# Attention denominators: two diagonal products on TensorE, or one VectorE operation

### What does this kernel compute?

```python
r, k, v = jnp.split(rkv, 3, axis=-1)
r = jax.nn.sigmoid(r)
k = jnp.exp(k)
kv = k * v
u = jnp.concatenate([kv, k], axis=-1)
nu = jnp.exp(jnp.concatenate([nu_log, nu_log]))
gamma = jnp.exp(nu_log + gamma_log) - 1.0
lam = jnp.exp(-nu)
...
_, y = jax.lax.associative_scan(combine, (a, u), axis=1)      # y[t] = lam * y[t-1] + u[t]
u1, u2 = jnp.split(y, 2, axis=-1)
x = (u1 + gamma * kv) / (u2 + gamma * k + 1e-06) * r
return jnp.einsum('blu,uh->blh', x, W_o) + b_o
```

### What does the change do?

`den_sum` leaves PE. On DVE a new `den_sum` forms u + (gamma - 1) * k in one operation on SBUF, ahead of `gate` in DVE's loop body; here `gamma` is the kernel's exp(nu_log + gamma_log), and `gamma_less` the reference's gamma. `denominator` reads its operand from `den_r` in SBUF and not from PSUM, and writes in place. The numerators stay on PE.

```diff
+                    step.mark(v.tensor_scalar(gamma_less[:, :], col_tmp[:, 1:2], -1.0, None, ALU.add))
...
             def keys(b):
...
-                    act.wait_ge(den_done, b - 1)
+                    act.wait_ge(den_summed, b - 1)
...
             def scan_k(b):
 
                 dve.wait_ge(ex_k_ready, b + 1)
+                return step.mark(v.tensor_tensor_scan(u_k[:, b % 2, :], lam_row[:, :], ex_k[:, b % 2, :], 0.0, ALU.mult, ALU.add))
+
+            def den_sum(b, scanned):
+
+                step.after(scanned)
                 if b >= 2:
-                    dve.wait_ge(den_done, b - 1)
-                v.tensor_tensor_scan(u_k[:, b % 2, :], lam_row[:, :], ex_k[:, b % 2, :], 0.0, ALU.mult, ALU.add).then_inc(u_k_ready, 1)
+                    dve.wait_ge(gate_ready, b - 1)
+                v.scalar_tensor_tensor(den_r[:, b % 2, :], ex_k[:, b % 2, :], gamma_less[:, :], u_k[:, b % 2, :], ALU.mult, ALU.add
+                                       ).then_inc(den_summed, 1)
...
             def denominator(b):
 
-                dve.wait_ge(den_done, b + 1)
+                dve.wait_ge(den_summed, b + 1)
                 dve.wait_ge(ex_ready, b + 1)
-                if b >= 2:
-                    dve.wait_ge(gate_ready, b - 1)
-                v.scalar_tensor_tensor(den_r[:, b % 2, :], den_ps[:, :], DEN_EPS, ex_r1[:, b % 2, :], ALU.add, ALU.mult
+                v.scalar_tensor_tensor(den_r[:, b % 2, :], den_r[:, b % 2, :], DEN_EPS, ex_r1[:, b % 2, :], ALU.add, ALU.mult
                                        ).then_inc(den_ready, 1)
...
                 if 2 <= i < B + 2:
-                    scan_k(i - 2)
+                    scanned = scan_k(i - 2)
                     product(i - 2)
+                    den_sum(i - 2, scanned)
...
-            def den_sum(b):
-
-                pe.wait_ge(u_k_ready, b + 1)
-                if b >= 1:
-                    pe.wait_ge(den_ready, b)
-                mm(den_ps[:, :], diag_gam[:, :], ex_k[:, b % 2, :], start=True, stop=False)
-                mm(den_ps[:, 1:L], diag_lam[:, :], u_k[:, b % 2, 0:L - 1], start=False, stop=True).then_inc(den_done, 1)
...
-                if 2 <= i < B + 2:
-                    den_sum(i - 2)
```

More of the change, by code:

```diff
@@ L169, in macaron @@
         gamma = sb("gamma", [P, 1])
+        gamma_less = sb("gamma_less", [P, 1])
         neg_br = sb("neg_br", [P, 1])
@@ L282, in macaron @@
         count2_ps = [a[:, TILES * E // 2:TILES * E // 2 + E] for a in rank2_ps]
-        r_ps, k_ps, v_ps, att_ps, den_ps, num_ps = up_ps[0], up_ps[1], ht_ps[0], ht_ps[1], tr[1], y_ps[1]
+        r_ps, k_ps, v_ps, att_ps, num_ps = up_ps[0], up_ps[1], ht_ps[0], ht_ps[1], y_ps[1]
         x_loaded = [sem(f"x_loaded{b}") for b in range(B)]
@@ L365, in macaron @@
         kv_ready = sem("kv_ready")
-        u_k_ready = sem("u_k_ready")
         u_kv_ready = sem("u_kv_ready")
-        den_done = sem("den_done")
+        den_summed = sem("den_summed")
         num_done = sem("num_done")
```

### What did one profiled run look like?

One profiled execution on the slowest core, in us unless ns is written; L12 is line 12 of the kernel. 1 busy time (PEld: TensorE's weight loads), 2 busy tenths in 40 slices (PEclk: granted clock), 3 DMA queues, 4 the chain that ended last, 5 costly groups with the idle time before them and its releaser, 6 DMA issues. The chain is left out here.

```text
span 286.8 us, 5689 instructions
## 1 busy us (share of the span) xinstructions
PE 246.0 (86%) x1349; PEld 184.3 (64%) x1349; DVE 195.1 (68%) x694; ACT 191.1 (67%) x499; POOL 153.5 (54%) x181
## 2 busy tenths in 40 slices
PE   3996037999999997599999999999866899999991
PEld 2996034699999994143544655656443699999990
DVE  3975895598777776335586996899985666665550
ACT  2459510698888886549277387575736798888870
POOL 8270005777777577777100005337575777666666
PEclk9999999999999999669999999999995999999998
DMA  6999501234454845212000000001123545411100
GB/s 189 238 341 222 89 0 26 49 87 96 96 111 84 97 113 115 57 48 57 22 1 0 2 1 31 30 25 41 41 86 114 163 135 145 138 56 49 47 21 8
DMA packets 27879, 23.49 MB, mean 82 GB/s; under 512 B 4538, under 2 KB 24137, under 8 KB 27848
## 3 DMA queue, kind: packets, MB, share of 16 engines
q1 hardware_dynamic: 23304, 13.86, 18.9%
q0 software_dynamic: 4544, 9.26, 14.5%
HBM read 13.18 MB, written 10.38 MB: 82 GB/s over the span
## 5 line engine op out<-in xcount | busy, mean ns | idle before, releaser
L510 POOL DMA_INDIRECT slot_scratch<-rows_mem,pos x32 | 33.0, 1030 | 59.8 <-ACT rows_mem L759 35.7
L1048 DVE TENSOR_TENSOR hid<-up_ps,silu 128x256 f32<-128x256 f32 x78 | 33.1, 425 | 36.2 <-ACT silu L616 35.3
L499 POOL DMA_INDIRECT gathered<-xn_scratch,src_tok x39 | 37.2, 955 | 35.5 <-DVE src_tok L1029 23.9
L1443 PEld LDWEIGHTS y_ps<-down_half,ht 128*128 128x128 f32 x312 | 46.2, 190 | 7.1 <-issue 1.2
L1443 PE MATMUL y_ps<-down_half,ht 128*128 x312 | 47.8, 276 | 0.2
L523 POOL DMA_INDIRECT out<-rows_mem,x_xn x36 | 35.4, 982 | 15.3 <-issue 12.9
L608 ACT ACTIVATE xt_hi<-tr,cols 128x128 fp32r<-128x128 f32 x78 | 28.6, 367 | 20.7 <-PE tr L1407 20.6
L1416 PE MATMUL up_ps<-up_hi,xt_hi 128*128 x78 | 38.5, 494 | 3.1 <-DVE xt_lo L1039 3.1
L515 POOL DMA_INDIRECT x_xn<-y_scratch,pos_i x32 | 31.3, 978 | 11.5 <-issue 9.4
L616 ACT ACTIVATE silu<-up_ps 128x256 f32<-128x256 f32 x78 | 29.9, 384 | 6.2 <-PE up_ps L1418 6.2
L1039 DVE SCALAR_TENSOR_TENSOR xt_lo<-tr,cols,xt_hi 128x128 fp32r<-128x128 f32 x78 | 27.1, 349 | 6.3 <-ACT xt_hi L608 6.3
(11 more groups left out here) (251 smaller groups left out, 543.7 us busy)
## 6 DMA issues: line engine op xcount, KB each, us to landing
x_xn<-slot_scratch SPq DMA_DIRECT2D x39, 72.0 KB, 1.9
y_scratch<-y_out SPq DMA_DIRECT2D x13, 201.0 KB, 3.3
xn_scratch<-rows_mem SPq DMA_DIRECT2D x8, 260.0 KB, 6.8
x_xn<-in_L_attn_inputs SPq DMA_DIRECT2D x8, 256.0 KB, 4.5
up_raw<-in_L_ffn_up_w SPq DMA_DIRECT2D x1, 2048.0 KB, 9.1
slot_scratch<-empty_row SPq DMA_DIRECT2D x9, 72.0 KB, 6.4
gathered<-xn_scratch,src_tok POOLq DMA_INDIRECT x39, 3.3
out<-rows_mem,x_xn POOLq DMA_INDIRECT x36
```

Source lines behind the costliest of these rows:

```text
L499: pool.indirect_dma_start(gathered[:, j % GATHER_BUFS, :], None, xn_dram, bass.IndirectOffsetOnAxis(ap=src_tok[:, j:j + 1], axis=0)).then_ ...
L510: pool.indirect_dma_start(slot_dram, bass.IndirectOffsetOnAxis(ap=pos2[:, t:t + 1], axis=0), rows_out[:, t, :], None).then_inc(scattered[g ...
L1048: v.tensor_tensor(hid[:, n % HID_BUFS, :], up_ps[n % 2][:, 0:HID], silu[:, n % 2, :], ALU.mult).then_inc(hid_ready, 1)
L1443: last = mm(y_ps[n % 2][:, 0:D], ht[:, n % HT_BUFS, c * P:(c + 1) * P], down_half[:, at], start=c == 0, stop=c == 1)
```

### How long did it take before?

| what | value |
|---|---|
| median of 3 runs (lowest to highest) | 288.67 us (287.67 to 289.37) |
| the profiled execution's own time | 288.49 us |
| its span in the trace | 286.8 us |
| PE busy, share of the span | 246.0 us, 86% |
| DVE busy | 195.1 us, 68% |
| ACT busy | 191.1 us, 67% |
| POOL busy | 153.5 us, 54% |
| granted TensorE clock, mean | 0.966 of full speed |

### Faster or slower?

The kernel now needs 0.94% more time.

| | before | after |
|---|---|---|
| median of all executions (lowest to highest) | 288.51 us (287.59 to 289.80), 13 | 292.05 us (289.40 to 293.80), 13 |
| ratio to before, 95% interval | | 1.0094 (1.0065 to 1.0124) |
| the profiled execution's own time | 288.49 us | 293.15 us |
| its span | 286.8 us | 291.4 us |
| PE busy | 246.0 us | 242.2 us |

The kernel became slower by about 0.9% by the ratio, 3.54 us by the medians, and its executions spread over 4.4 us where those of before spread over 2.2 us. The ratios leave out executions more than 1.5% above the fastest of their kernel, while the medians in this document are of all executions. The profiled execution after, 293.15 us, is one of the long ones, so its trace has to account for more than the medians do: 4.6 us between the two spans.

The account below looks back on a forecast made before the run. The prediction took the attention loop through ACT's rows and PE's transposes as the bound, with PE full mostly because denominators fill time. 288.67 - 2.0 (loop gain) + 0.8 (DVE) = 287.5 us, range 286.4 to 289.1.

Parts of the forecast that it names:

- the forecast gain: Attention loop: about 2.0 us saved, 1.72 us from one early iteration and about 0.3 us from a later one.
- ACT's rows and PE's transposes set the pace of the loop: Attention loop: output product, ACT's rows, PE's transposes, copy and projections set the pace; denominators mostly fill PE's time meanwhile.
- the late wait of 0.76 us: Late in the attention: PE finishes the denominators and still waits 0.76 us for ACT before the transposes.
- Late in the loop, taking the products away only lengthens PE's wait: Late attention iterations: PE already waits for ACT's rows, so removing the denominators only lengthens that wait.
- One early iteration gives 1.72 us, and one later one about 0.3 us: Attention loop: early, ACT idles 2.50 us behind the denominators, so 1.72 us is gained and kept; later, about 0.3 us.
- DVE's added operation costs 0.8 us at the end: Last two batches: about 0.67 us added per batch, one gap of 0.54 us absorbing part, so 0.8 us comes back.
- The strongest way to slower is PE losing its clock in the last iterations, 290.0 us: Last iterations: about 10 us of late PE work stretched by a quarter adds 2.5 us; slower by over 0.5%: 0.13.

### Why was the prediction wrong?

The prediction was 287.5 us, faster by 1.2 us, and at the strongest 290.0 us the other way; the measured median is 292.05 us against 288.51 us.

**The main cause is TensorE's clock, low at the start of the second expert layer, where PE sets the pace.** To test it, unread products (matrix products whose result nothing reads, there only to occupy PE) were put into PE's waits from 200 to 224 us. With nothing else altered the changed kernel then took 289.32 us in place of 292.05 (ratio to the kernel before 0.9979, interval 0.9942 to 1.0016, in place of 1.0094, 1.0065 to 1.0124), while the same filling left the kernel before where it was (288.62 against 288.68 us). In the profiled executions the third to fifth tile of that layer took 3.86 us after and 2.24 us before, with consecutive products 0.43 us apart in place of 0.23, at a granted clock of 0.50 in place of 1.00. In the loop PE's clock fell too, to between 0.50 and 0.60, in waits that the change opened; in the traced execution this used up the forecast gain.

Point by point:

- *ACT's rows and PE's transposes set the pace of the loop.* Right. The waits of PE for ACT's rows grew to 1.2 to 2.3 us, and the loop did not get shorter by the work taken off PE. One reading behind it was off: the late wait of 0.76 us is that of the weight load ahead of the transposes. PE's own matmuls have no wait on record there, as the denominators ended just when the rows were ready (179.47 us, transposes at 179.53), and the longest late one is 0.29 us.
- *Late in the loop, taking the products away only lengthens PE's wait.* This step failed. A longer wait was not free on PE: behind a wait of 2.00 us the clock was at 0.55 to 0.60 from 156 to 160 us, and the next stretch of the loop took 4.42 us in place of 3.06. So the output product of iteration 7 came 1.6 us later than before in the profiled execution, where the prediction had it 2.0 us earlier; counted from the transposes of iteration 2, this part of the loop took 56.90 us in place of 54.34.
- *One early iteration gives 1.72 us, and one later one about 0.3 us.* The early gain is there where the clock holds: with unread products put back on PE in every iteration but that one, the stretch from the transposes of iteration 2 to the first output product took 9.67 us, and 11.39 us with that one filled too. That kernel took 287.07 us in the median (seven of ten executions at 286.7 to 287.2 us, three at 289 to 290 us), against 288.74. In the changed kernel the gain was spent where it arose: the stretch took 11.27 us, against 11.39 before, as the clock fell behind a wait of 2.31 us (0.75 on average from 130 to 135 us). Nor does it show in the times of kernels that leave PE idle in the loop: the products taken off PE with nothing added on DVE gave 289.04 us against 288.74, and leaving PE idle in the loop, with the waits from 200 to 224 us filled, 289.32 us against 289.07 with the loop filled as well. Both are +0.3 us where the sum had -2.0, and the two kernels with PE idle in the loop spread over about 5 us, so that neither is told from nothing. The later gain of 0.3 us was not separated by any run.
- *DVE's added operation costs 0.8 us at the end.* The size fits. With unread products both in the loop and from 200 to 224 us the changed kernel was 0.45 us over the kernel before with the latter filling, in the median, and 0.7 us in the trace (23.52 against 22.80 us from the output product of iteration 7 to the last). The operation took 0.74 us, against the 0.67 us taken from a like one.
- *The strongest way to slower is PE losing its clock in the last iterations, 290.0 us.* The right mechanism, and it did act there: the granted clock was 0.57 from 200 to 208 us, against 1.00 before. But it was priced at this one spot. It acts in the loop as well and, the largest part, at the start of the layer behind, for which the sum had no term: there PE is the bound, the clock sets the pace directly, and filling PE's waits from 200 us on gave back 2.73 us.

The difference between the two kernels can be walked in three steps of medians: 0.45 us (DVE's operation), 0.25 us (PE idle in the loop, its gain and its falls together) and 2.73 us (the clock from 200 us on). They add up to 292.05 - 288.62 = 3.43 us by construction, so the sum proves nothing; of the three only the last is clear of the spread.

What brings the clock down at the second layer's start is not shown. It is not only PE's idle time in the loop: with unread products in place of the denominators in every iteration, the kernel still took 290.67 us, and 289.07 us with the waits from 200 to 224 us filled too. In the trace of the former PE was busy 6.30 us of 200 to 208 us, against 6.78 before; the clock fell at about 207 us and not at 216, was back by 218, and was down again at 224, when the third tile came. In the kernel before it was down from 216 to 223 us, where PE is not the bound, and back when the third tile came. That a slightly longer wait, by DVE's operation, moved the fall from the one place to the other is what these traces suggest; no run changed that alone. Nor does the operation bring it every time, as the seven short executions of the kernel with one iteration left unfilled suggest: they took 286.7 to 287.2 us with the operation in place.

The Trainium skill, page "TensorE: Matmul & The Clock Gate", section "HAM oscillation — how this bites in real kernels", tells of a loop whose compute between waits is short and whose PE drops to the lower clock again at the waits; it advises restructuring or padding so that PE stays warm. The waits of the loop that the Trainium skill tells of there are for a DMA and longer than its compute. The traces agree in kind only: here PE waits for ACT, 2.00 us before 157 and 1.22 us before 170 us, in iterations of 10 to 13 us, and the granted clock behind these waits was 0.51 to 0.60.

The same page of the Trainium skill, section "Part 1: The HAM clock gate (the "warmup" mystery)", states that the point at which the clock rises early in a kernel varies from run to run. The traces show the like for its falls: behind a wait of 2.00 us in the same iteration of the loop the clock fell in the changed kernel's trace, and stayed up in that of the changed kernel with the waits from 200 us on filled.

Left open: what decides whether a given wait brings the clock down, and with it why the changed kernel meets the second layer's start at a low clock. There is one trace for each kernel, so how many falls a typical execution of the loop has was not counted.

### What carries over to other kernels?

When work leaves an engine that seems full, ask what it does in the time set free: here, waits of PE of 1.2 to 2.3 us that recurred in a loop used up what the work taken away had gained, and the larger bill came in a later stage that PE bounds. Price such a change with the clock as a rival of its own, at every place where PE is the bound behind a stretch of waits, and expect a spread of executions and not one number. A test of the clock is cheap: put unread products of the same size back where the work was, and into the waits of the stages behind, as filling the loop alone left 1.9 us of the loss here.

### What did the runs show of the hardware?

- The same wait acts differently in two traces: behind the waits of iterations 4 and 5 (1.65 and 2.00 us) the clock fell once and held once each (in the changed kernel's trace and in that of the same kernel filled from 200 us on, which have the same loop).
- Mean clock and time are not in step: the three shortest executions of the kernel with the products taken off PE (286.1 to 286.3 us) had a mean granted clock of 0.947, the ones at 288.9 to 289.5 us 0.949 to 0.950. So the mean clock does not rank the executions; that it matters more where the clock is low than for how long is what this suggests.
- With the clock held, a 128x512 fp32 product is issued every 0.86 us (158.58 to 159.44 us in the kernel before; two records in the trace, 0.43 us apart); at a granted clock of 0.50, the lower of its two levels (1.2 of 2.4 GHz), every 1.71 us (157.91 to 159.62 us in the changed kernel).
